# Graph convolution with batch norm: single rows in every third group, edge sums to the last half tile, and a batch norm put together from two parts

## Chip, cores and metric

One core of a Trainium2 chip. The metric is the device time of one execution in microseconds (us), lower is better.

## What is computed

```python
# x 3125x256, src/dst/rel 50000 (dst sorted), weight 8x256x256, all f32 / int32
all_h = jnp.einsum('ni,rio->nro', h, weight)
msg   = all_h[src, rel]
agg   = jax.ops.segment_sum(msg, dst, num_segments=3125)
mean  = jnp.mean(agg, axis=0)
var   = jnp.mean(jnp.square(agg - mean), axis=0)
out   = (agg - mean) * jax.lax.rsqrt(var + 1e-5) * gamma + beta
return layernorm(x + out)            # over the 256 features, eps 1e-5
```

## The kernel before

The order of the products is turned round: for each node and relation the rows of `x` at the sources are summed first, and the sum is multiplied with the relation's weight.

**Chunks.** The 50000 edges are 391 chunks of 128 (the last one short). GpSimd (POOL) gathers the 128 rows of one chunk with one indirect DMA into one of 16 slots of `rows` (`gather`, line 313), with the sources in `staged`, which ScalarE (ACT) fills four chunks at a time (`stage`, line 388). VectorE (DVE) builds a 0/1 matrix `select` of 8 relations x 16 nodes (line 571), two chunks ahead. TensorE (PE) multiplies the rows with it (`sum_chunk`, line 790: two matmuls, of 128 features each), and DVE adds the window of 16 nodes into `ring`, a ring of four node tiles in SBUF (`add_window`, line 577). An f32 matmul is two records of TensorE in the profile, each with a weight load (PEld) of its own; these are called passes below.

**Phases.** 16 chunks are one phase and finish one tile of 128 nodes. In the next phase PE puts the 32 matmuls of that tile's projection (`project`, line 755, `STEPS` = 32: 16 for each half `o` of the output features) between its chunks, two or three behind each (`steps_behind`). ACT copies both halves from PSUM to `agg_t` (line 391), clears the tile in the ring (line 435), and DVE takes batch norm statistics of it (line 546). At a phase's start DVE reads the 16 places of its windows into registers (line 599) and folds the ring's margin (lines 588 and 590). There are 23 phases in a loop, and a rest of 23 chunks (`REST`, k = 0 to 22) written out. In the rest PE projects tile 22 behind k = 2 to 11 and tile 23 behind k = 12 to 22, and tile 24, the last, after the margin fold, all 64 passes at a stretch.

**Single rows.** Of every four phases (`PERIOD` = 4, five periods, `LEFT` = 3 phases over) the last phase's last chunk is not gathered: SyncE (SP) reads its 128 sources into registers, 16 at a time (line 214), and issues one DMA of one row for each (line 218). It may start when the period before has been multiplied. The whole of `x` is loaded into `z` for the last stage (lines 277 and 278), on SP's queue too, ahead of the single rows and after slot 15 has been gathered for the first time.

**The end.** For each half of the features: statistics of the last two tiles, `bn_aggr` over 25 tiles' statistics (line 551), a square root on ACT, four small operations on DVE. Then ACT and POOL scale `agg_t`, PE turns it back, `x` is added, and a layer norm and the stores follow tile by tile.

A flag (`violations`) sends data that do not fit these assumptions (sorted, 16 nodes to a window, tiles finished by their chunk) to a general path; here it is 0. Waits are semaphores written by hand; each engine's order is the order of the code.

Of the kernel before, what the change touches and what calls it, by code (L numbers as in the profile page):

```python
# [30 lines left out]
P = 128  # L31
# [32 lines left out]
NODE_0 = PAD_TILES * P + SHIFT  # L64
BN_STEPS = 4
GROUP = 5
GROUPS = TILES // GROUP

# [11 lines left out]
def build(nc, x, src, dst, rel, weight, gamma, beta, out):  # L80
    with ExitStack() as ctx:
# [36 lines left out]
        stats = sb("stats", [P, HALVES, PAD_TILES + TILES, 6])  # L118
        bn = sb("bn", [P, HALVES, 2])
        bn_sd = sb("bn_sd", [P, HALVES])  # L120
        bn_rs = sb("bn_rs", [P, HALVES])
# [33 lines left out]
        flag_ready = sem("flag_ready")  # L155
        part_started = sem("part_started")
        first_staged = sem("first_staged")
        single_in = sem("single_in")
        sp_fetched = sem("sp_fetched")
        stage_loaded = [sem(f"stage_loaded{h}") for h in range(PARTS)]  # L160
# [18 lines left out]
        g_turned, g_shift = sem("g_turned"), sem("g_shift")  # L179
        g_projected, g_agg = sem("g_projected"), sem("g_agg")  # L180
        tail = sem("tail")
        bn_sd_ready, bn_ready = sem("bn_sd_ready"), sem("bn_ready")
# [72 lines left out]
        def _(sp):  # L255

            with nc.allow_non_contiguous_dma(reason="512 values"):
                sp.dma_start(staged[:, 0, :], src[0:PART * P].rearrange("(k e) -> e k", e=P)).then_inc(first_staged, 16)
            load_blocks(sp, dst_rows, dst, dst_in)
# [17 lines left out]
            sp.dma_start(z[:, 0:TILES - 1, :], x[0:full, :].rearrange("(t p) f -> p t f", p=P)).then_inc(x_in, 16)  # L277
            sp.dma_start(z[0:LAST_NODES, TILES - 1, :], x[full:NODES, :]).then_inc(x_in, 16)  # L278

# [3 lines left out]
            with sp.If(bad < 1):  # L283
                with sp.Fori(0, PERIODS) as j:

                    sp.wait_ge(multiplied, (j * PERIOD + 1) * PHASE)
                    for first in range(0, SP_ROWS, ROW_LOAD):
                        fetch_rows(sp, mybir.EngineType.SP, j, first, ROW_LOAD, sp_fetched)

# [13 lines left out]
        def _(pool):  # L303
# [17 lines left out]


            pool.wait_ge(first_staged, 16)
            gather_part(0, PART)
            for h in range(1, PARTS):
# [48 lines left out]
        def _(act):  # L374
# [15 lines left out]
            def copy_agg(o, column, count, done):  # L390
                act.activation(agg_t[:, o, bass.ds(column, count)], proj[:, o, 0:count], ACT.Copy).then_inc(done, 1)  # L391

            act.wait_ge(first_staged, 16)
            act.sem_inc(stage_loaded[0], 1)
# [25 lines left out]
            with act.If(bad < 1):  # L420
                def stage_next(i, h):

                    act.wait_ge(multiplied, (i + 1) * PHASE + (h + 1) * PART)
                    stage(h, (i + 1) * PHASE + h * PART)

                with act.Fori(0, PHASES) as i:
                    for h in range(PARTS):
                        stage_next(i, h)
                        if h == 1:
                            act.wait_ge(projected[0], i + 1)  # L430
                            copy_agg(0, (i - 1 + PAD_TILES) * P, P, agg_copied[0])
# [3 lines left out]
                    act.activation(ring[:, :, :, bass.ds(((i + RING_TILES - 1) & (RING_TILES - 1)) * P, P)],  # L435
                                   zeros[:, None, None, :].to_broadcast([P, HALVES, RELS, P]),
                                   ACT.Copy).then_inc(tile_cleared, 1)
                for n in range(PARTS, -(-REST // PART)):
# [45 lines left out]
        def _(dve):  # L484
            steps = [0]

            def then(ins):
# [22 lines left out]
                                   float((TILES - 1) * P), ALU.is_ge, ALU.mult))  # L510
            then(dve.tensor_tensor(bounds[:, 0, :], bounds[:, 1, :], chunk_no[:, 2, :], ALU.max))
            then(dve.tensor_scalar(bounds[:, 0, :], bounds[:, 0, :], float(-SHIFT), None, ALU.add))
            then(dve.tensor_scalar(bounds[:, 1, :], chunk_no[:, 3, :],
                                   float((RING_TILES - 2) * P - WINDOW - SHIFT), None, ALU.add))
            then(dve.memset(z[:, TILES - 1, :], 0.0))
            dve.sem_inc(padded, 1)
# [30 lines left out]

            def batch_norm(h):

                dve.wait_ge(tail, bn_step(h, 1))  # L550
                dve.bn_aggr(bn[:, h, :], stats[:, h, PAD_TILES:, :].rearrange("p t s -> p (t s)")).then_inc(tail, 1)
                dve.wait_ge(bn_sd_ready, h + 1)
# [10 lines left out]
            with dve.If(bad < 1):  # L563
# [56 lines left out]
                for k in range(REST):  # L620
# [18 lines left out]
                fold_margin(PHASES, CHUNKS)  # L639
                for o in range(HALVES):  # L640
                    for slot in (TILES, TILES + 1):
                        dve.wait_ge(agg_copied[o], slot + 1)
                        last = measure(o, slot, slot * P, P)
                    last.then_inc(tail, 1)
                    if o == 0:
                        batch_norm(0)
            with dve.Else():
# [22 lines left out]
                for o in range(HALVES):  # L670

                    measure(o, PAD_TILES, NODE_0, P - SHIFT).then_inc(tail, 1)
                    if o == 0:
                        batch_norm(0)

            batch_norm(1)

# [56 lines left out]
        def _(pe):  # L734
# [9 lines left out]

            def project(at, steps, free, done):

                for n in steps:
                    o, m = n // (STEPS // 2), n % (STEPS // 2)  # L750
                    r, h = m // HALVES, m % HALVES
                    if m == 0:
                        pe.wait_ge(*free[o])
                        pe.wait_ge(weight_in, 16)
                    last = pe.matmul(proj[:, o, 0:P], w_sb[:, r, h, o * P:(o + 1) * P],  # L755
                                     ring[:, h, r, bass.ds(at, P)], start=(m == 0), stop=(m == STEPS // 2 - 1))
                    if m == STEPS // 2 - 1:
                        last.then_inc(done[o], 1)
# [21 lines left out]
            with pe.If(bad < 1):  # L780
                def sum_chunk(c, k, gathers, period=None):
                    if period is None:
                        pe.wait_ge(gathered[k], gathers * 16)
                    else:
                        pe.wait_ge(sp_fetched, (period + 1) * (SP_ROWS * 16))
                    pe.wait_ge(selected, c + 1)
                    pe.wait_ge(window_added, c + 1)
# [25 lines left out]
                for n in range(LEFT):  # L813
                    run_phase(PERIODS * PERIOD + n, PERIODS * (PERIOD - 1) + n + 1)
                start = LAST_AT + FOLD_LAG
                for k in range(REST):
                    c = PHASES * PHASE + k
                    last_slot = k % PHASE == PHASE - 1
                    sum_chunk(c, k % PHASE, PHASES - PERIODS + 1 if last_slot else PHASES + 1 + k // PHASE)
                    if k == FOLD_LAG:  # L820
                        pe.wait_ge(window_added, c - FOLD_LAG + SUM_SLOTS)
                    if FOLD_LAG <= k < start:
                        project((TILES - 3) % RING_TILES * P, steps_behind(k, FOLD_LAG, start),
                                [(agg_copied[o], PHASES + 1) for o in range(HALVES)], projected)
                    if k == start:
                        pe.wait_ge(window_added, c - FOLD_LAG + SUM_SLOTS)
                    if k >= start:
                        project((TILES - 2) % RING_TILES * P, steps_behind(k, start, REST),
                                [(agg_copied[o], PHASES + 2) for o in range(HALVES)], projected)
                pe.wait_ge(margin_folded, PHASES + 1)  # L830
                project((TILES - 1) % RING_TILES * P, range(STEPS),
                        [(agg_copied[o], PHASES + 3) for o in range(HALVES)], projected)
            with pe.Else():
# [72 lines left out]
```

## Time and profile before

| | |
|---|---|
| time, median of 3 runs | 532.94 us (532.45 to 533.86) |
| profiled execution: time, span | 533.82 us, 531.1 us |
| TensorE, TensorE weight load busy | 439.2 us, 410.9 us |
| GpSimd, VectorE, ScalarE busy | 376.1 us, 307.7 us, 100.3 us |
| mean granted TensorE clock | 0.945 |

Times inside the execution are microseconds from the start of its span. A busy share of an engine is an average over stages; what an engine waited for stands in the rows below.

### The profile page before, as it was taken

The numbers are of one execution on the slowest core, as the hardware profiler recorded it, in microseconds if no ns is written. First come the engines' busy times: TensorE is split into PE (matmuls) and PEld (weight loads), VectorE is DVE, ScalarE is ACT, GpSimd is POOL, SyncE is SP. The second block draws the span as 40 slices with busy tenths as digits, with TensorE's granted clock in tenths as the row PEclk, the third lists the DMA queues.
The fourth block names the chain that finished last, engine by engine and source line by source line (L and its number), as shares of the span: only waits on it lengthen the run. The fifth ranks groups of instructions, "written<-read, shape, count | busy, mean of one in ns | idle before, by whom it ended". The sixth has DMA issues, their size and how long they took to land.

```text
span 531.1 us, 13605 instructions
## 1 busy us (share of the span) xinstructions
PE 439.2 (83%) x3338; PEld 410.9 (77%) x3338; DVE 307.7 (58%) x1009; ACT 100.3 (19%) x210; POOL 376.1 (71%) x405
## 2 busy tenths in 40 slices
PE   2888985498888988988988988988988988899873
PEld 1887985498888887977877977977887977789762
DVE  7564663267665655655655555565655555455476
ACT  6021110111222012012022022022022022020155
POOL 6777777577777777777777777777777777777222
PEclk9999888699899989889999989899989999999988
DMA  8494333233333333333333333333333333333006
GB/s 246 121 313 140 109 111 104 83 108 108 105 110 103 111 104 108 109 104 109 104 109 108 104 111 103 108 107 105 111 102 108 106 103 109 102 108 105 14 16 227
DMA packets 30623, 60.77 MB, mean 114 GB/s; under 512 B 8117, under 2 KB 18246, under 8 KB 30582
## 3 DMA queue, kind: packets, MB, share of 16 engines
q0 software_dynamic: 18528, 50.57, 32.7%
q1 hardware_dynamic: 11640, 9.56, 5.8%
q8 instruction: 12, 0.20, 0.2%
q14 instruction: 29, 0.24, 0.1%
q10 hardware_dynamic: 414, 0.20, 0.1%
HBM read 57.10 MB, written 3.20 MB: 114 GB/s over the span
## 4 chain that ended last, share of the span: by engine, by line
PE 48%; issue 12%; POOL 12%; SPq 10%; DVE 8%; DVEq 5%; DMA 2%; ACT 1%; POOLq 0%; ACTq 0%
PE sums L790 26%; PE proj L755 22%; POOL rows L313 12%; SPq L218 7%; DVEq L599 3%; DVE ring L577 2%; SPq L214 2%; DVE ring L588 1%; DMA rows<-in_x,staged 1%; DVE ring L590 1%; DVE select L571 1%; SPq L278 1%; DVE ln_stats L689 1%; DVEq L588 1%; ACT z L479 1%
## 5 line engine op out<-in xcount | busy, mean ns | idle before, releaser
L313 POOL DMA_INDIRECT rows<-in_x,staged x386 | 367.0, 951 | 122.7 <-issue 112.8
L790 PE MATMUL sums<-select,rows 128*128 128x128 f32 x1544 | 260.4, 295 | 57.9 <-DVE select L571 33.7
L790 PEld LDWEIGHTS sums<-select,rows 128*128 128x128 f32 x1544 | 214.2, 202 | 82.2 <-DVE select L571 38.5
L577 DVE TENSOR_TENSOR ring<-ring,sums 128x256 f32 x391 | 164.8, 421 | 158.2 <-PE sums L790 153.7
L755 PE MATMUL proj<-ring,w_sb 128*128 128x128 f32 x1664 | 253.7, 284 | 0.7 <-DVE ring L590 0.7
L755 PEld LDWEIGHTS proj<-ring,w_sb 128*128 128x128 f32 x1664 | 225.0, 201 | 0.9 <-DVE ring L590 0.9
L571 DVE TENSOR_SCALAR select<-lattice,key 128x128 f32<-128x128 f32 x391 | 117.5, 301 | 9.2 <-DVE ring L590 5.8
L388 ACT ACTIVATE staged<-source 128x4 int32 (+1 forms) x97 | 19.7, 205 | 342.3 <-PE sums L790 342.2
L435 ACT ACTIVATE ring<-zeros 128x2048 f32 x23 | 43.9, 1911 | 0.0
L588 DVE TENSOR_TENSOR ring<-ring (+1 forms) x24 | 10.3, 428 | 39.4 <-issue 39.4
L391 ACT ACTIVATE agg_t<-proj 128x128 f32 (+1 forms) x52 | 14.4, 277 | 67.9 <-PE proj L755 67.9
L546 DVE BATCH_NORM_STATS2 stats<-agg_t (+2 forms) x56 | 13.4, 279 | 5.1 <-ACT agg_t L391 5.0
L369 POOL TENSOR_SCALAR z<-z,ln_rs,ln_shift 128x256 f32<-128x256 f32 x5 | 2.8, 559 | 16.2 <-DVE ln_shift L707 16.2
L790 PE MATMUL sums<-select,single_rows 128*128 128x128 f32 x20 | 3.6, 311 | 12.6 <-DMA single_rows<-in_x 12.6
L364 POOL TENSOR_SCALAR agg_t<-agg_t,bn_scale,bn_shift 128x640 f32<-128x640 f32 (+1 forms) x6 | 5.3, 897 | 10.9 <-DVE bn_shift L560 10.9
L790 PEld LDWEIGHTS sums<-select,single_rows 128*128 128x128 f32 x20 | 3.0, 218 | 12.8 <-issue 12.8
L882 PE MATMUL sums<-ident,agg_t 128*128 128x128 f32 x32 | 5.8, 291 | 4.1 <-DVEq L678 2.9
L882 PEld LDWEIGHTS sums<-ident,agg_t 128*128 128x128 f32 x32 | 4.0, 148 | 4.7 <-issue 3.1
L590 DVE TENSOR_SCALAR ring<-zeros 128x256 f32 (+1 forms) x24 | 7.1, 295 | 0.8
L689 DVE BATCH_NORM_STATS2 ln_stats<-z 128x6 f32<-128x256 f32 x16 | 6.5, 407 | 1.7 <-PE proj L880 1.7
L684 DVE TENSOR_TENSOR z<-z,sums 128x256 f32<-128x256 f32 x16 | 6.5, 405 | 1.2 <-PE sums L882 1.2
L479 ACT ACTIVATE z<-z,ln_shift,ln_rs 128x256 f32<-128x256 f32 x10 | 5.8, 594 | 2.4 <-DVE ln_shift L707 2.4
(80 smaller groups left out, 72.5 us busy)
## 6 DMA issues: line engine op xcount, KB each, us to landing
single_rows<-in_x SPq DMA_DIRECT2D x640, 1.0 KB
rows<-in_x,staged POOLq DMA_INDIRECT x386, 2.8
z<-in_x SPq DMA_DIRECT2D x1, 3072.0 KB
w_sb<-in_L_gnn_weight SPq DMA_DIRECT2D x1, 2048.0 KB
out<-z SPq DMA_DIRECT2D x3, 640.0 KB
out<-z SPq DMA_DIRECT2D x1, 512.0 KB
out<-z SPq DMA_DIRECT2D x1, 384.0 KB
out<-z SPq DMA_DIRECT2D x1, 256.0 KB
```

The source lines that it names most:

```text
L218: eng.dma_start(single_rows[first + e:first + e + 1, :], x[bass.ds(sources[e], 1), :]).then_inc(done, 16)
L313: pool.indirect_dma_start(out=rows[0:edges, slot, :], out_offset=None, in_=x[:, :], in_offset=bass.IndirectOffsetOnAxis(ap=indices, axis=0 ...
L388: act.activation(staged[:, h, :], source[:, bass.ds(column, PART)], ACT.Copy).then_inc(stage_loaded[h], 1)
L391: act.activation(agg_t[:, o, bass.ds(column, count)], proj[:, o, 0:count], ACT.Copy).then_inc(done, 1)
L435: act.activation(ring[:, :, :, bass.ds(((i + RING_TILES - 1) & (RING_TILES - 1)) * P, P)], zeros[:, None, None, :].to_broadcast([P, HALVES ...
L546: return dve.bn_stats(stats[:, o, bass.ds(slot, 1), :], agg_t[:, o, bass.ds(column, count)])
L571: dve.tensor_scalar(select[:, k % SEL_SLOTS, :, :], lattice[:, :, :], key[:, bass.ds(c, 1)], None, ALU.is_equal).then_inc(selected, 1)
L577: dve.tensor_tensor(ring[:, :, :, bass.ds(at, WINDOW)], ring[:, :, :, bass.ds(at, WINDOW)], sums[:, k % SUM_SLOTS, 0:DIM].rearrange("p (h ...
L588: dve.tensor_tensor(to, to, of, ALU.add).then_inc(margin_added, 1)
L599: _, places = nc.values_load_multi_w_load_instructions(place[0:1, bass.ds(i * PHASE, PHASE)], engines=(mybir.EngineType.DVE,), min_val=0, ...
L755: last = pe.matmul(proj[:, o, 0:P], w_sb[:, r, h, o * P:(o + 1) * P], ring[:, h, r, bass.ds(at, P)], start=(m == 0), stop=(m == STEPS // 2 ...
L790: last = pe.matmul(sums[:, k % SUM_SLOTS, half], rows[:, k, half] if period is None else single_rows[:, half], select[:, k % SEL_SLOTS, :, ...
```

## The change

The diff has five parts.

1. `PERIOD` is 3: seven periods and two phases over, so seven chunks come as single rows. SP issues 96 rows of each, ACT the other 32, in blocks of four behind its `stage` in a period's first two phases.
2. SP issues the single rows of the first period first, and `x` after them.
3. The first chunk's sources come with a DMA of their own, so that the first gather waits for 128 numbers and not for 512.
4. In the rest PE projects tile 22 behind k = 1 to 9 and tile 23 behind k = 11 to 18. Tile 24 is projected in two parts of 64 nodes: the first behind k = 19 to 22, the second after the last window. The margin is folded at k = 8. A fourth bound guards the new part.
5. The statistics of tiles 0 to 23 are aggregated before the last projection has ended; with the last tile's 6 numbers they make 12, over which the last `bn_aggr` goes in place of 150.

```diff
-LAST_AT = 10
-PERIOD = 4
+LAST_AT, HALF_AT = 9, 17
+HALF_TILE = P // 2
+REST_STEPS = [(1, 10), (LAST_AT + 2, HALF_AT + 2), (HALF_AT + 2, None)]
+PERIOD = 3
-SP_ROWS, ROW_LOAD = 128, 16
+SP_ROWS, ROW_LOAD = 96, 16
+ACT_ROWS, ACT_BLOCK = P - SP_ROWS, 4
...
-                sp.dma_start(staged[:, 0, :], src[0:PART * P].rearrange("(k e) -> e k", e=P)).then_inc(first_staged, 16)
+                sp.dma_start(staged[:, 0, 0:1], src[0:P].rearrange("(k e) -> e k", e=P)).then_inc(chunk_0_staged, 16)
+                sp.dma_start(staged[:, 0, 1:PART],
+                             src[P:PART * P].rearrange("(k e) -> e k", e=P)).then_inc(first_staged, 16)
...
-            sp.wait_ge(gathered[PHASE - 1], 16)
-            sp.wait_ge(padded, 2)
...
-                with sp.Fori(0, PERIODS) as j:
-
-                    sp.wait_ge(multiplied, (j * PERIOD + 1) * PHASE)
+                def fetch_chunk(j):
                     for first in range(0, SP_ROWS, ROW_LOAD):
                         fetch_rows(sp, mybir.EngineType.SP, j, first, ROW_LOAD, sp_fetched)
+
+                fetch_chunk(0)
+                load_x()
+                with sp.Fori(1, PERIODS) as j:
+
+                    sp.wait_ge(multiplied, (j * PERIOD + 1) * PHASE)
+                    fetch_chunk(j)
...
-                with act.Fori(0, PHASES) as i:
+                def run_phase(i, j=None, first=0):
                     for h in range(PARTS):
                         stage_next(i, h)
+                        if j is not None and first + h * ACT_BLOCK < ACT_ROWS:
+
+                            fetch_rows(act, mybir.EngineType.Activation, j, SP_ROWS + first + h * ACT_BLOCK, ACT_BLOCK, act_fetched)
...
+                    if k == LAST_AT - 1:
+                        fold_margin(PHASES, c + 1)
+
                 for o in range(HALVES):
-                    for slot in (TILES, TILES + 1):
-                        dve.wait_ge(agg_copied[o], slot + 1)
-                        last = measure(o, slot, slot * P, P)
-                    last.then_inc(tail, 1)
+                    dve.wait_ge(agg_copied[o], TILES + 1)
+                    measure(o, TILES, TILES * P, P).then_inc(before_measured, 1)
+                for o in range(HALVES):
+                    dve.wait_ge(before_measured, o + 1)
+                    dve.bn_aggr(bn_before[:, o, :], stats[:, o, PAD_TILES:TILES + 1, :].rearrange("p t s -> p (t s)")
+                                ).then_inc(before_aggregated, 1)
...
+                for o in range(HALVES):
+                    dve.wait_ge(agg_copied[o], TILES + 2)
+                    dve.bn_stats(bn_parts[:, o, 3 * BN_PIECES:], agg_t[:, o, (TILES + 1) * P:(TILES + 2) * P]
+                                 ).then_inc(tail, 1)
...
+                    batch_norm(o, bn_parts[:, o, :])
...
+                    if k >= half:
+                        project((TILES - 1) % RING_TILES * P, steps_behind(k, half, REST), last_free, projected,
+                                slice(0, HALF_TILE))
+                pe.wait_ge(window_added, CHUNKS + SUM_SLOTS)
+                project((TILES - 1) % RING_TILES * P, range(STEPS), last_free, projected, slice(HALF_TILE, P))
```

TensorE's instructions at the end of the rest, before: the last four chunks (two matmuls of `sums` each, with three projection matmuls of tile 23 behind each), and with the last of them the last tile's 32.

```order
L790 MATMUL sums<-select,rows 128x128 x2
L755 MATMUL proj<-ring,w_sb 128x128 x3
L790 MATMUL sums<-select,rows 128x128 x2
L755 MATMUL proj<-ring,w_sb 128x128 x3
L790 MATMUL sums<-select,rows 128x128 x2
L755 MATMUL proj<-ring,w_sb 128x128 x3
L790 MATMUL sums<-select,rows 128x128 x2
L755 MATMUL proj<-ring,w_sb 128x128 x35
```

The same place in the changed kernel, with the last chunk of tile 23's projection ahead of it.

```order
L843 MATMUL sums<-select,rows 128x128 x2
L806 MATMUL proj<-ring,w_sb 128x128 x4
L843 MATMUL sums<-select,rows 128x128 x2
L806 MATMUL proj<-ring,w_sb 128x64 x8
L843 MATMUL sums<-select,rows 128x128 x2
L806 MATMUL proj<-ring,w_sb 128x64 x8
L843 MATMUL sums<-select,rows 128x128 x2
L806 MATMUL proj<-ring,w_sb 128x64 x8
L843 MATMUL sums<-select,rows 128x128 x2
L806 MATMUL proj<-ring,w_sb 128x64 x40
```

Tile 24's 32 matmuls of 128 columns have become 64 of 64 columns, 32 of them behind the last four chunks, eight behind each.

ScalarE's instructions in a phase's first half, before: staging of two groups of sources, then the copy of the projection's first half.

```order
L388 ACTIVATE staged<-source 128x4
L423 REGISTER_ALU
L388 ISA
L388 ACTIVATE staged<-source 128x4
L391 ISA
L391 ACTIVATE agg_t<-proj 128x128
```

The same place in the changed kernel, in the first phase of a period (`L223` reads sources into registers, `L227` issues a row).

```order
L410 ACTIVATE staged<-source 128x4
L223 ISA
L223 TENSOR_LOAD single_src
L227 ISA
L227 DMA single_rows<-in_x 1x256
L227 ISA
L227 DMA single_rows<-in_x 1x256
L227 ISA
L227 DMA single_rows<-in_x 1x256
L227 ISA
L227 DMA single_rows<-in_x 1x256
L446 REGISTER_ALU
```

A load of sources and four row DMAs now stand behind each of the eight stagings of a period's first two phases, ahead of what ACT does next.

## Rows read from the trace of the kernel before

**Rows 1.** Waits of GpSimd, whole span: us in total, times, longest us

```profile
POOL rows L313 <- issue: 112.8, 370, 0.4
POOL rows L313 <- ACT staged L388: 7.6, 15, 3.3
```

**Rows 2.** Groups of GpSimd's gathers, 4 to 98.4 us, then 104.4 to 491 us

```profile
L313 POOL DMA_INDIRECT rows<-in_x,staged x75 | 71.8, 957 | 24.9 <-issue 22.2 <-DMA staged<-in_src 2.3 <-ACT staged L388 0.3
...
L313 POOL DMA_INDIRECT rows<-in_x,staged x309 | 293.2, 949 | 94.2 <-issue 90.3 <-ACT staged L388 4.0
```

**Rows 3.** Timeline of TensorE in the rest, chunks k = 11, 12 and 22

```profile
480.72 0.71 PE L790 MATMUL sums<-select,rows 128*128 128x128 f32 x4 [0.91 <-DMA rows<-in_x,staged]
481.27 1.06 PE L755 MATMUL proj<-ring,w_sb 128*128 128x128 f32 x8
482.17 0.61 PE L790 MATMUL sums<-select,rows 128*128 128x128 f32 x4
...
493.39 0.61 PE L790 MATMUL sums<-select,rows 128*128 128x128 f32 x4
493.84 0.83 PE L755 MATMUL proj<-ring,w_sb 128*128 128x128 f32 x6
495.40 7.41 PE L755 MATMUL proj<-ring,w_sb 128*128 128x128 f32 x64 [0.72 <-DVE ring L590]
```

**Rows 4.** Timeline, stretches of 0.1 us from 480.70 on: weight loads, then matmuls

```profile
480.72 0.19 PEld L790 LDWEIGHTS sums<-select,rows 128*128 128x128 f32 x1 [1.10 <-DMA rows<-in_x,staged]
480.72 0.30 PEld L790 LDWEIGHTS sums<-select,rows 128*128 128x128 f32 x2 [1.10 <-DMA rows<-in_x,staged]
480.72 0.41 PEld L790 LDWEIGHTS sums<-select,rows 128*128 128x128 f32 x3 [1.10 <-DMA rows<-in_x,staged]
480.72 0.38 PE L790 MATMUL sums<-select,rows 128*128 128x128 f32 x1 [0.91 <-DMA rows<-in_x,staged]
480.72 0.49 PE L790 MATMUL sums<-select,rows 128*128 128x128 f32 x2 [0.91 <-DMA rows<-in_x,staged]
```

**Rows 5.** Timeline, start of the execution: start us, us, engine, instruction

```profile
0.73 0.46 SPq L258 DMA_DIRECT2D staged<-in_src  x1
4.11 1.16 POOL L313 DMA_INDIRECT rows<-in_x,staged  x1 [2.31 <-DMA staged<-in_src]
5.58 0.94 POOL L313 DMA_INDIRECT rows<-in_x,staged  x1 [0.31 <-issue]
10.94 0.14 DVE L538 TENSOR_SCALAR violations<-bounds 1x1 int32<-1x1 f32 x1
27.33 4.87 SPq L278 DMA_DIRECT2D z<-in_x  x1
```

**Rows 6.** Chain that ended last, landings: the first sources, the rows of k = 11

```profile
0.73 3.09 DMA staged<-in_src
...
476.85 3.83 DMA rows<-in_x,staged
```

**Rows 7.** Timeline around the first chunk of single rows

```profile
97.49 0.95 POOL L313 DMA_INDIRECT rows<-in_x,staged  x1 [0.30 <-issue]
99.41 1.20 PE L790 MATMUL sums<-select,single_rows 128*128 128x128 f32 x4 [12.63 <-DMA single_rows<-in_x]
100.72 0.20 ACT L388 ACTIVATE staged<-source 128x4 int32 x1 [16.97 <-PE sums L790]
101.73 0.94 POOL L313 DMA_INDIRECT rows<-in_x,staged  x1 [3.30 <-ACT staged L388]
```

**Rows 8.** Timeline of GpSimd's last gather

```profile
490.61 0.91 POOL L313 DMA_INDIRECT rows<-in_x,staged  x1 [0.30 <-issue]
```

**Rows 9.** Chain that ended last, SP's register loads and a row's landing: start us, us

```profile
32.33 0.49 SPq L282
...
33.56 1.00 SPq L214
...
42.31 1.15 SPq L214
...
90.48 1.15 SPq L214
...
97.94 1.24 DMA single_rows<-in_x
```

**Rows 10.** Timeline of ScalarE and VectorE around one phase's end

```profile
208.64 0.20 ACT L388 ACTIVATE staged<-source 128x4 int32 x1 [4.85 <-PE sums L790]
209.33 0.28 ACT L391 ACTIVATE agg_t<-proj 128x128 f32 x1 [0.48 <-PE proj L755]
215.13 0.48 DVE L546 BATCH_NORM_STATS2 stats<-agg_t  x2
```

**Rows 11.** Groups of VectorE: bn_aggr over 150 numbers and over 6

```profile
L551 DVE BATCH_NORM_AGGREGATE bn<-stats 128x2 f32<-128x150 f32 x2 | 1.7, 832 | 0.1
L695 DVE BATCH_NORM_AGGREGATE ln<-ln_stats 128x2 f32<-128x6 f32 x25 | 2.3, 155 | 0.3
```

**Rows 12.** Windows: stretch, its us, busy us of PE, PEld, DVE, ACT, POOL, granted clock, DMA share, GB/s

```profile
89.90:103.50 13.60, 4.09 (x18) 3.92 (x18) 1.02 (x3) 1.69 (x3) 8.08 (x9) 0.50 0.28 82
188.90:192.30 3.40, 1.63 (x11) 1.23 (x10) 1.39 (x5) 2.15 (x2) 2.49 (x3) 1.00 0.38 118
192.30:195.70 3.40, 3.40 (x17) 3.40 (x17) 2.19 (x9) 0.20 (x1) 2.78 (x3) 0.50 0.38 109
495.40:502.80 7.40, 7.40 (x64) 7.21 (x64) 2.26 (x8) 1.39 (x3) 0.86 (x1) 1.00 0.01 2
```

More of the change, by code:

```diff
@@ L65 @@
 BN_STEPS = 4
+BN_PIECES = 2
 GROUP = 5
@@ L119, in build @@
         bn = sb("bn", [P, HALVES, 2])
+        bn_before = sb("bn_before", [P, HALVES, 2])
+        bn_parts = sb("bn_parts", [P, HALVES, 3 * BN_PIECES + 6])
         bn_sd = sb("bn_sd", [P, HALVES])
@@ L156, in build @@
         part_started = sem("part_started")
+        chunk_0_staged = sem("chunk_0_staged")
         first_staged = sem("first_staged")
         single_in = sem("single_in")
-        sp_fetched = sem("sp_fetched")
+        sp_fetched, act_fetched = sem("sp_fetched"), sem("act_fetched")
         stage_loaded = [sem(f"stage_loaded{h}") for h in range(PARTS)]
@@ L180, in build @@
         g_projected, g_agg = sem("g_projected"), sem("g_agg")
+        before_measured, before_aggregated = sem("before_measured"), sem("before_aggregated")
+        before_packed = sem("before_packed")
         tail = sem("tail")
@@ L274, in _, with load_x @@
             full = (TILES - 1) * P
-            sp.wait_ge(gathered[PHASE - 1], 16)
-            sp.wait_ge(padded, 2)
-            sp.dma_start(z[:, 0:TILES - 1, :], x[0:full, :].rearrange("(t p) f -> p t f", p=P)).then_inc(x_in, 16)
-            sp.dma_start(z[0:LAST_NODES, TILES - 1, :], x[full:NODES, :]).then_inc(x_in, 16)
+            def load_x():
+                sp.wait_ge(padded, 2)
+                sp.dma_start(z[:, 0:TILES - 1, :], x[0:full, :].rearrange("(t p) f -> p t f", p=P)).then_inc(x_in, 16)
+                sp.dma_start(z[0:LAST_NODES, TILES - 1, :], x[full:NODES, :]).then_inc(x_in, 16)
             sp.wait_ge(single_in, 16)
@@ L283, in _ @@
             with sp.If(bad < 1):
-                with sp.Fori(0, PERIODS) as j:
-                    sp.wait_ge(multiplied, (j * PERIOD + 1) * PHASE)
+                def fetch_chunk(j):
                     for first in range(0, SP_ROWS, ROW_LOAD):
                         fetch_rows(sp, mybir.EngineType.SP, j, first, ROW_LOAD, sp_fetched)
+                fetch_chunk(0)
[3 more added lines that the diff above has]
+                    fetch_chunk(j)
+            with sp.Else():
+                load_x()
             for first, end in SETS:
@@ L320, in gather_part @@
                     gather(h * PART + k, staged[0:edges, h, k:k + 1], gathered[h * PART + k], edges)
+            pool.wait_ge(chunk_0_staged, 16)
+            gather(0, staged[:, 0, 0:1], gathered[0])
             pool.wait_ge(first_staged, 16)
-            gather_part(0, PART)
+            for k in range(1, PART):
+                gather(k, staged[:, 0, k:k + 1], gathered[k])
             for h in range(1, PARTS):
@@ L391, in copy_agg @@
                 act.activation(agg_t[:, o, bass.ds(column, count)], proj[:, o, 0:count], ACT.Copy).then_inc(done, 1)
+            act.wait_ge(chunk_0_staged, 16)
             act.wait_ge(first_staged, 16)
@@ L437, in _ @@
                                    ACT.Copy).then_inc(tile_cleared, 1)
+                act.wait_ge(single_in, 16)
+                with act.Fori(0, PERIODS) as j:
+                    for n in range(PERIOD):
+                        run_phase(j * PERIOD + n, j, n * PARTS * ACT_BLOCK)
+                for n in range(LEFT):
+                    run_phase(PERIODS * PERIOD + n)
                 for n in range(PARTS, -(-REST // PART)):
@@ L511, in _ @@
             then(dve.tensor_tensor(bounds[:, 0, :], bounds[:, 1, :], chunk_no[:, 2, :], ALU.max))
+            then(dve.tensor_scalar(bounds[:, 1, :], chunk_no[:, 0, :], float(PHASES * PHASE + HALF_AT),
+                                   float((TILES - 1) * P + HALF_TILE), ALU.is_ge, ALU.mult))
+            then(dve.tensor_tensor(bounds[:, 0, :], bounds[:, 0, :], bounds[:, 1, :], ALU.max))
             then(dve.tensor_scalar(bounds[:, 0, :], bounds[:, 0, :], float(-SHIFT), None, ALU.add))
@@ L514, in _ @@
                                    float((RING_TILES - 2) * P - WINDOW - SHIFT), None, ALU.add))
+            for n in range(BN_PIECES):
+                dve.memset(bn_parts[:, :, 3 * n], float((NODES - P + n) // BN_PIECES)).then_inc(before_packed, 1)
             then(dve.memset(z[:, TILES - 1, :], 0.0))
@@ L546, in measure, with batch_norm @@
                 return dve.bn_stats(stats[:, o, bass.ds(slot, 1), :], agg_t[:, o, bass.ds(column, count)])
-            def batch_norm(h):
+            def batch_norm(h, measured):
                 dve.wait_ge(tail, bn_step(h, 1))
-                dve.bn_aggr(bn[:, h, :], stats[:, h, PAD_TILES:, :].rearrange("p t s -> p (t s)")).then_inc(tail, 1)
+                dve.bn_aggr(bn[:, h, :], measured).then_inc(tail, 1)
                 dve.wait_ge(bn_sd_ready, h + 1)
@@ L743, in steps_behind, with project @@
                 return range(a * STEPS // (end - first), b * STEPS // (end - first))
-            def project(at, steps, free, done):
+            def project(at, steps, free, done, columns=slice(0, P)):
                 for n in steps:
@@ L754, in project @@
                         pe.wait_ge(weight_in, 16)
-                    last = pe.matmul(proj[:, o, 0:P], w_sb[:, r, h, o * P:(o + 1) * P],
-                                     ring[:, h, r, bass.ds(at, P)], start=(m == 0), stop=(m == STEPS // 2 - 1))
-                    if m == STEPS // 2 - 1:
+                    count = columns.stop - columns.start
+                    last = pe.matmul(proj[:, o, columns], w_sb[:, r, h, o * P:(o + 1) * P],
+                                     ring[:, h, r, bass.ds(at + columns.start, count)],
+                                     start=(m == 0), stop=(m == STEPS // 2 - 1))
+                    if m == STEPS // 2 - 1 and columns.stop == P:
                         last.then_inc(done[o], 1)
@@ L785, in sum_chunk @@
                         pe.wait_ge(sp_fetched, (period + 1) * (SP_ROWS * 16))
+                        pe.wait_ge(act_fetched, (period + 1) * (ACT_ROWS * 16))
                     pe.wait_ge(selected, c + 1)
@@ L814, in _ @@
                     run_phase(PERIODS * PERIOD + n, PERIODS * (PERIOD - 1) + n + 1)
-                start = LAST_AT + FOLD_LAG
                 for k in range(REST):
@@ L819, in _ @@
                     sum_chunk(c, k % PHASE, PHASES - PERIODS + 1 if last_slot else PHASES + 1 + k // PHASE)
[L820 to L823, printed above, removed]
+                    (t22, t22_end), (t23, t23_end), (half, _) = REST_STEPS
+                    last_free = [(agg_copied[o], PHASES + 3) for o in range(HALVES)]
+                    if k == t22:
+                        pe.wait_ge(window_added, PHASES * PHASE + SUM_SLOTS)
+                    if t22 <= k < t22_end:
+                        project((TILES - 3) % RING_TILES * P, steps_behind(k, t22, t22_end),
                                 [(agg_copied[o], PHASES + 1) for o in range(HALVES)], projected)
[L825 to L828, printed above, removed]
+                    if k == t23:
+                        pe.wait_ge(window_added, PHASES * PHASE + LAST_AT + SUM_SLOTS)
+                    if t23 <= k < t23_end:
+                        project((TILES - 2) % RING_TILES * P, steps_behind(k, t23, t23_end),
                                 [(agg_copied[o], PHASES + 2) for o in range(HALVES)], projected)
-                pe.wait_ge(margin_folded, PHASES + 1)
-                project((TILES - 1) % RING_TILES * P, range(STEPS),
-                        [(agg_copied[o], PHASES + 3) for o in range(HALVES)], projected)
+                    if k == half:
+                        pe.wait_ge(margin_folded, PHASES + 1)
+                        pe.wait_ge(window_added, PHASES * PHASE + HALF_AT + SUM_SLOTS)
+                    if k >= half:
[3 more added lines that the diff above has]
+                project((TILES - 1) % RING_TILES * P, range(STEPS), last_free, projected, slice(HALF_TILE, P))
             with pe.Else():
```

13 lines of the change are left out of this document (8 added, 5 removed).

## Prediction

> **What bounds the kernel now.** TensorE has the most busy time on the page (439.2 of 531.1 us), so I first read whom the engines wait for. GpSimd's waits show 370 of its gathers held up by nothing that another engine does [rows 1]: it issues one gather after another, 0.95 us busy and 0.30 us between them. Its groups give the rate: 309 gathers in 387.4 us, 1.254 us each, and the first 75 at (71.8 + 22.2 + 0.3) / 75 = 1.257 us [rows 2]. A phase of 16 gathers is 20.1 us. TensorE's phase is 64 + 64 passes; the last projection runs 64 passes in 7.41 us, and without the first one, 0.38 us, that is 0.1116 us a pass [rows 3, 4]: 14.3 us a phase at full clock. So GpSimd sets the rate, and TensorE follows it and waits.
>
> Three places stand outside that rate. One: the first gather starts at 4.11 us, after its sources' DMA [rows 5, 6]. Two: at the first chunk of single rows TensorE waits 12.63 us. GpSimd runs on until its 16 slots are full and then stands 3.30 us, 3.0 us more than it does between any two gathers [rows 7]. So it bears a TensorE that is late by 12.6 - 3.3 = 9.3 us. Three: the last gather starts at 490.61 us [rows 8]; TensorE starts the last chunk at 493.39 us, starts the last tile at 495.40 and ends it at 502.81 us [rows 3], 12.2 us behind the last gather's start. From there the chain is batch norm, layer norm and stores, 28.3 us, which the change leaves alone but for `bn_aggr`.
>
> **What each part costs or gives.** Negative is earlier.
>
> *Two gathers fewer.* 384 for 386, at 1.254 us: **-2.5 us**. It counts in full, since nothing else holds GpSimd. In return SP and ACT issue 896 rows for 640. SP takes (90.48 - 42.31) / 6 = 8.03 us for a load of 16 sources and 16 rows [rows 9]. Six such groups are 48.2 us, against 47 gathers x 1.254 = 58.9 us in a period: hidden, with 10 us to spare.
>
> *Single rows ahead of `x`.* Before, SP came to them at 33.56 us, behind a load of `x` at 27.33 that held its queue for 4.87 us [rows 5, 9]. Now it starts behind the flag (10.94 + 0.14 us [rows 5]) and a register load (1.2 us, as from 32.33 to 33.56 [rows 9]): at about 12.4. Six groups later it is 60.6, and the last row lands 1.24 us on [rows 9], at about 62. The 48th chunk is due behind the 47th, gathered at 3.5 + 46 x 1.257 = 61.3 and landed some 3 us later, at 64. Even 9.3 us late would cost GpSimd nothing. The stall goes: **-3.0 us**. `x`, now issued at 61, is hidden under the next period's 10 us to spare.
>
> *ACT's rows.* A block is a load (1.15 us at most) and four rows at (8.03 - 1.15) / 16 = 0.43 us: 2.9 us. Behind it on ACT stand a copy of the projection, at 209.33, and the ring's clearing. DVE takes its statistics of the copy at 215.13 [rows 10], so with 2.9 us more it has 2.6 us left. GpSimd has its 9.3 us. Nothing.
>
> *First chunk's own DMA.* The DMA took 3.09 us from 0.73 [rows 6]. At worst a quarter of the numbers takes as long: nothing. At best it is like a landed single row, 1.24 us; but the second gather (5.58 us before) then waits for the other three chunks' DMA, which can't land before 3.82 us and is issued some 0.3 us later, so it starts at 4.4 and the gain is at most 1.2. I take the middle, **-0.6 us**.
>
> Together the last gather starts 6.1 us earlier, at 484.5 us.
>
> *The rest and the last tile.* Ahead of k = 11 stand 8 passes more than before, 0.9 us, which the wait for its rows (0.91 us) takes in [rows 3]. That chunk's gather starts 11 x 1.254 = 13.8 us ahead of the last one, and landed 3.83 us after its start before, the last chunk's 2.8 us after [rows 3, 6, 8]; I take 3.3. From there TensorE has, without a pause: k = 11 to 18 with 4 + 8 passes each, 96 x 0.1116 = 10.7 us (gathers: 10.0 us); 16 passes for the sums of k = 19 to 22, 1.8 us; and 128 passes of 64 columns, 64 of them before the loop ends and 64 after. A last latency of 0.2 us is added. The trace has no pass of full weights with 64 columns. Below it is bounded by half a pass, 0.056 us, if the columns set the time, above by a whole one, 0.1116, if the weight load does. I read it from the start of a burst [rows 4]: the first matmul alone lasts 0.38 us, where a later one ends 0.11 us after the one before and lasts 0.61 - 3 x 0.1116 = 0.275 [rows 3]. The extra 0.105 us is its own weight load, hidden behind no matmul. The weight loads end at 0.19, 0.30 and 0.41 us, 0.11 apart, though the second had no matmul to wait for but the first. So a weight load takes about as long as 128 columns do, and 64 columns save next to nothing: I take 0.109.
>
> The Trainium skill (TensorE: Matmul & The Clock Gate, LDWEIGHTS) says that a weight load takes its columns over 1.2 in ns, 107 ns for 128, and by that the 128 passes are 13.7 us. By the same page's section on the back-to-back issue gap matmuls of up to 64 columns come some 25 ns apart, two for an f32 pass, and by that they would be 6.4 us. The trace's burst agrees with the first.
>
> 128 x 0.109 = 14.0 us. The end of TensorE lies at -13.8 + 3.3 + 10.7 + 1.8 + 14.0 + 0.2 = 16.2 us behind the last gather's start, where it was 12.2: **+4.0 us** (3.5 with a landing of 2.8, 4.5 with 3.8). What was hidden in the gathers' time is not: the last four chunks have 20 passes each, 2.2 us, for 1.25 us of gather, and the second half costs as much as the whole tile did. The fold and the wait for the last window (0.72 us and what lies ahead of it), which stood in the open, are covered now; that is in the sum.
>
> *Batch norm.* `bn_aggr` takes 0.832 us over 150 numbers and 0.155 over 6 [rows 11], 0.0047 for each further one: 0.18 over 12. One of the two lies on the path, behind TensorE's last pass: **-0.65 us**. The earlier aggregation (two of 0.83 us and four small ones, some 3 us) lies under the last 64 passes, 7.0 us.
>
> Sum: -2.5 - 3.0 - 0.6 + 4.0 - 0.65 = -2.75 us, against the profiled execution's 533.82 us: 531.1. That execution lies 0.88 us above the median of 532.94, so the forecast is **530.2 us**. About 0.3%, 1.6 us, is what a measurement of this kernel tells from no change.
>
> **Rivals.**
> *Half-wide passes at half price.* 128 x 0.056 = 7.2 us in place of 14.0: TensorE ends 9.4 us behind the last gather, and the kernel is at 523.4 us. For it: the columns are halved. Against it: the 0.11 us between weight loads. 0.13.
>
> *The clock falls in the last half (other side).* The granted clock was 1.0 from 188.9 to 192.3 with TensorE busy 1.63 of 3.4 us, and 0.50 (1.2 for 2.4 GHz) in the 3.4 us that followed; it was 0.50 too in the long wait. In the last projection, busy throughout, it stayed at 1.0 [rows 12]. A pass of 64 columns fills the array half of its time, while its weight load stands in the open. If that counts as idle, the last 64 passes take up to 7.0 us more: 537.2 us. It ends slower once over 4.4 us of the 7.0 come. The Trainium skill (same page, the section on the HAM clock gate) says that the clock is set by how busy TensorE has been. Which half-filled passes are, no row shows: 0.15, half of it slower.
>
> *The change doesn't do what it says:* single rows still over 9.3 us late. That needs 0.1 us more for each of 96 rows and as much again; the stall's 3.0 us stay, and the time is 533.2 us. 0.03.
>
> *TensorE is behind from the start of the rest.* A phase's gap can bring 3.4 us at 0.50 [rows 12]. At 12 passes a chunk it can't catch up, so 1.7 us stay in the sum: 531.9 us. 0.14.
>
> **Numbers.** The forecast has 0.55, its own range 528.4 to 531.9. Faster by over 0.3% (below 531.3): 0.46 of it, the half price 0.13, and 0.06 of the last rival: 0.65. Slower (above 534.5): 0.08 of the clock, and 0.04 for two of the costs together: 0.12. The rest, 0.23, is within 0.3%. The range takes in the half price and part of the clock: 523.3 to 533.8 us.
>
> **What would show it.** The last gather at about 484.5 us, 384 of them, no wait above 0.4 us on the way. No wait for single rows over some 2 us, also with ACT's part. In the rest, weight loads of the 64-column matmuls 0.107 to 0.11 us apart: a half tile of 64 passes in 7.0 us; at 3.6 us I am wrong by 6.9 us. TensorE's last pass 16.2 us behind the last gather. `bn_aggr` at 0.18 us. A granted clock of 1.0 over the last 27 us; 0.50 there is the rival. A wait of GpSimd for ACT in the first two phases of a period would show that ACT's rows are not free.

## Result and the profile after

The changed kernel takes 530.18 us (median of 6 runs, 529.11 to 530.85), the kernel before 533.73 us beside it; the ratio is 0.9931, 95% interval 0.991 to 0.9952: a small gain, but clear of none. The forecast was 530.2 us. Its profiled execution has a span of 527.3 us for 531.1; it is the fastest of the six (529.11 us), and the six spans go up to 529.0.

GpSimd's waits in the changed kernel (us in total, times, longest), SP's wait for the sources of the single rows, and the group of GpSimd's gathers:

```profile
POOL rows L332 <- issue: 112.2, 368, 0.3
POOL rows L332 <- ACT staged L410: 4.6, 15, 0.3
SPq L294 <- DMA single_src<-in_src: 3.3, 1, 3.3
...
L332 POOL DMA_INDIRECT rows<-in_x,staged x384 | 364.3, 949 | 118.3 <-issue 112.2 <-ACT staged L410 4.6 <-DMA staged<-in_src 1.6
```

Between gathers no wait is longer than 0.3 us: the one of 3.30 us [rows 1, 7] is gone. The timeline at the start, at the first single chunk, and at the last gather:

```profile
3.37 1.17 POOL L332 DMA_INDIRECT rows<-in_x,staged  x1 [1.58 <-DMA staged<-in_src]
...
16.98 46.61 SPq L227 DMA_DIRECT2D single_rows<-in_x  x96
...
65.52 0.68 PE L843 MATMUL sums<-select,single_rows 128*128 128x128 f32 x4
...
71.30 0.68 PE L843 MATMUL sums<-select,rows 128*128 128x128 f32 x4 [3.98 <-DMA rows<-in_x,staged]
...
483.53 0.91 POOL L332 DMA_INDIRECT rows<-in_x,staged  x1 [0.30 <-issue]
```

The first gather starts 0.74 us earlier [rows 5], the last one 7.1 us earlier [rows 8]. TensorE no longer waits for single rows; it waits 3.98 us once for gathered rows while `x`, issued from 63.64 us on, is being loaded, and no gather of GpSimd waits over 0.3 us for that. TensorE at the end of the rest, the last three chunks:

```profile
485.63 0.66 PE L843 MATMUL sums<-select,rows 128*128 128x128 f32 x4
486.13 1.90 PE L806 MATMUL proj<-ring,w_sb 128*128 128x64 f32 x16
487.87 0.66 PE L843 MATMUL sums<-select,rows 128*128 128x128 f32 x4
488.37 1.90 PE L806 MATMUL proj<-ring,w_sb 128*128 128x64 f32 x16
490.10 0.66 PE L843 MATMUL sums<-select,rows 128*128 128x128 f32 x4
490.60 9.04 PE L806 MATMUL proj<-ring,w_sb 128*128 128x64 f32 x80
```

From one chunk to the next are 2.23 us, 20 passes of 0.1117 us, whether they have 128 columns or 64 (before, a chunk here had 10 passes and came with its gather, 1.25 us). The last pass ends at 499.64 us, 16.1 us behind the last gather's start, where it was 12.2. Two narrow stretches show the weight loads (end of each at 484.01 + 0.30 and 484.12 + 0.30, 0.11 us apart), one the clock (columns as in [rows 12]), and the groups of VectorE the aggregations:

```profile
484.01 0.30 PEld L806 LDWEIGHTS proj<-ring,w_sb 128*128 128x128 f32 x2
484.12 0.30 PEld L806 LDWEIGHTS proj<-ring,w_sb 128*128 128x128 f32 x2
...
491.00:499.00 8.00, 8.00 (x74) 8.00 (x74) 3.49 (x13) 1.38 (x3) 0.77 (x1) 1.00 0.02 4
...
L685 DVE BATCH_NORM_AGGREGATE bn_before<-stats 128x2 f32<-128x144 f32 x2 | 1.4, 766 | 0.0
L590 DVE BATCH_NORM_AGGREGATE bn<-bn_parts 128x2 f32<-128x12 f32 x2 | 0.4, 209 | 0.1
```

The granted clock was 1.00 in that stretch, and the last `bn_aggr` fell from 0.832 [rows 11] to 0.209 us.

### The profile page after: what moved, and what is told of

Its sections match the earlier page's. It is cut to its first block, busy times and chain, and to the rows that moved or that the text cites. A ratio compares the mean times of both kernels' runs of the same rounds, so it can differ in the third digit from the quotient of the medians.

```text
span 527.3 us, 14984 instructions
## 1 busy us (share of the span) xinstructions
PE 442.7 (84%) x3402; PEld 412.5 (78%) x3402; DVE 313.4 (59%) x1017; ACT 100.2 (19%) x211; POOL 373.4 (71%) x403
## 4 chain that ended last, share of the span: by engine, by line
PE 55%; POOL 12%; DVE 11%; issue 11%; DVEq 7%; DMA 2%; ACT 1%; POOLq 0%; ACTq 0%
PE sums L843 30%; PE proj L806 24%; POOL rows L332 12%; DVEq L638 4%; DVE ring L616 3%; DMA rows<-in_x,staged 2%; DVE select L610 1%; DVE ring L627 1%; DVE ring L629 1%; DVEq L627 1%; DVE ln_stats L739 1%; ACT z L512 1%; DVE z L734 1%; DVEq L616 0%; DVEq L637 0%
## 5 line engine op out<-in xcount | busy, mean ns | idle before, releaser
L843 PE MATMUL sums<-select,rows 128*128 128x128 f32 x1536 | 257.0, 293 | 64.0 <-DVE select L610 35.0
L843 PEld LDWEIGHTS sums<-select,rows 128*128 128x128 f32 x1536 | 209.5, 199 | 90.7 <-DVE select L610 44.2
L806 PE MATMUL proj<-ring,w_sb 128*128 (+2 forms) x1728 | 257.0, 281 | 0.0
L806 PEld LDWEIGHTS proj<-ring,w_sb 128*128 128x128 f32 x1728 | 228.6, 198 | 0.0
L610 DVE TENSOR_SCALAR select<-lattice,key 128x128 f32<-128x128 f32 x391 | 123.8, 317 | 9.2 <-DVE ring L629 5.6
L461 ACT ACTIVATE ring<-zeros 128x2048 f32 (+1 forms) x23 | 43.9, 1910 | 0.0
L391 POOL TENSOR_SCALAR z<-z,ln_rs,ln_shift 128x256 f32<-128x256 f32 x5 | 2.7, 554 | 16.1 <-DVE ln_shift L757 16.1
L788 PE MATMUL turned<-ident,src_f 128*128 128x128 f32 (+1 forms) x4 | 1.1, 390 | 5.2 <-ACT src_f L404 5.2
L933 PE MATMUL proj<-z,ident 128*128 128x256 f32 x10 | 4.0, 487 | 1.4 <-ACT z L512 1.4
```

Of the source, the lines that this page charges most:

```text
L610: dve.tensor_scalar(select[:, k % SEL_SLOTS, :, :], lattice[:, :, :], key[:, bass.ds(c, 1)], None, ALU.is_equal).then_inc(selected, 1)
L806: last = pe.matmul(proj[:, o, columns], w_sb[:, r, h, o * P:(o + 1) * P], ring[:, h, r, bass.ds(at + columns.start, count)], start=(m == 0 ...
L843: last = pe.matmul(sums[:, k % SUM_SLOTS, half], rows[:, k, half] if period is None else single_rows[:, half], select[:, k % SEL_SLOTS, :, ...
```

## Experiments

Each starts from the changed kernel unless it says otherwise. Where a kernel ran several times, its median is told with its ratio to the kernel before, which ran beside it. Experiments 2, 3, 6 and 7 are one execution each and have no interval.

**1. The last tile in one part again.** Tile 23 goes behind k = 11 to 22, and the part of tile 24 behind k = 19 to 22 is gone, with its waits.

```diff
-REST_STEPS = [(1, 10), (LAST_AT + 2, HALF_AT + 2), (HALF_AT + 2, None)]
+REST_STEPS = [(1, 10), (LAST_AT + 2, CHUNKS - PHASES * PHASE), (None, None)]
...
-                project((TILES - 1) % RING_TILES * P, range(STEPS), last_free, projected, slice(HALF_TILE, P))
+                project((TILES - 1) % RING_TILES * P, range(STEPS), last_free, projected)
```

> The changed kernel with its last tile projected in one part of 128 nodes after the last window, as before; the fold stays at k = 8, tile 23 goes behind k = 11 to 22. Theory (a pass costs its weight load, so halves of a tile cost as much as the tile): 64 passes, 7.1 us, fewer on TensorE in the rest; the last pass ends about 11.5 us behind the last gather's start in place of 16.1, and the kernel takes 525.6 us, 4.6 us less than the changed kernel's 530.2. Rival (the early half is hidden under the gathers, and the second half is the shorter way): 2 to 3.5 us more than the changed kernel, 532 to 534 us.

525.8 us, ratio 0.9825 (0.9802 to 0.9847). The last gather stands where it stood, and the last pass ends at 494.96 us, 11.4 us behind it:

```profile
483.59 0.91 POOL L332 DMA_INDIRECT rows<-in_x,staged  x1 [0.30 <-issue]
...
486.76 8.20 PE L806 MATMUL proj<-ring,w_sb 128*128 128x128 f32 x70
```

So the split of the tile costs 4.4 us by the two medians and 4.7 by the last passes (5.7 by the two ratios), and this version beats both kernels. The forecast was 4.6.

**2. Weight loads of 64 columns in the last part.** It leaves out half of the output features of those 64 nodes.

```diff
-                    last = pe.matmul(proj[:, o, columns], w_sb[:, r, h, o * P:(o + 1) * P],
+                    last = pe.matmul(proj[0:outs, o, columns], w_sb[:, r, h, o * P:o * P + outs],
```

> The changed kernel, but the second half of the last tile is projected to 64 of each 128 output features only, so that each weight load has 64 columns for 64 moving columns; the other 64 features of those nodes are left out. Theory (the weight load sets a pass of 64 columns at 0.1117 us): the pass falls to about 0.056 to 0.06 us, the last 64 passes take 3.7 us for 7.1, the span is 3.4 us shorter than the changed kernel's 527.3. Rival (a fixed cost of an f32 pass of 0.11 us, whatever its columns): no change of the pass, span 527 to 528 us.

The same 80 records (16 with full loads, 64 with half ones), the clock while the 64 ran, ACT behind the last pass, and the clock after it:

```profile
491.90 5.77 PE L806 MATMUL proj<-ring,w_sb 128*128 128x64 f32 x80
...
493.90:497.60 3.70, 3.70 (x64) 3.63 (x63) 1.63 (x9) 0.57 (x2) 0.00 (x0) 1.00 0.04 9
...
497.89 0.81 ACT L430 ACTIVATE agg_t<-agg_t,bn_shift,bn_scale 128x512 f32<-128x512 f32 x1 [0.81 <-DVE bn_shift L599]
498.61 0.26 ACT L413 ACTIVATE agg_t<-proj 128x128 f32<-128x128 f32 x1
...
500.00:507.00 7.00, 5.51 (x21) 5.14 (x22) 3.60 (x10) 2.29 (x4) 3.25 (x4) 0.51 0.02 4
```

9.04 us became 5.77: a pass is (5.77 - 16 x 0.1117 - 0.2) / 64 = 0.059 us. The mechanism is shown: with the same moving columns, half the weight columns make half the pass. My 3.4 us for the span were wrong; it is 526.9 for 527.3, in one execution. TensorE came to these passes 1.3 us later (491.90 for 490.60), since the same gathers ran longer here: the last one starts at 484.61 us for 483.53. The batch norm's two halves, now 1.8 us of matmuls apart, stood in each other's way: the last pass ended at 497.67 us, but in ACT's order the scaling of the first half stands ahead of the copy of the second, and that copy started only at 498.61. So PE's next work came 3.82 us behind its last pass and not 2.96. And the clock was 0.51 from 500 to 507 us, where it was 0.76 in the changed kernel.

**3. `x` ahead of the first single rows.**

```diff
-                fetch_chunk(0)
-                load_x()
+                sp.wait_ge(gathered[PHASE - 1], 16)
+                load_x()
+                fetch_chunk(0)
```

> The changed kernel with the load of x put back ahead of the first period's single rows, behind slot 15's gather. Theory: SP comes to its 96 rows at about 33 us and is done with them at 33.6 + 48 + 1.2 = 83 us, 17 us behind the 65.5 us at which TensorE wants them; GpSimd bears some 9.3 of these and stands about 8 us once; time about 538 us. Rival (the stall of before came with 128 rows on one queue, not with the order): 96 rows are quick enough, GpSimd stands under 1 us, time as the changed kernel's, 530.

538.48 us. TensorE's and GpSimd's waits:

```profile
PE sums L844 <- DMA single_rows<-in_x: 14.6, 1, 14.6
POOL rows L333 <- ACT staged L411: 13.7, 17, 7.4
```

The rival is out: the stall comes back with 96 rows, at 7.4 us for a wait of 14.6. GpSimd bore 7.2 us here, where it was 9.3 before.

**4. Period of four.** The diff is `PERIOD = 4` for 3.

> The changed kernel with PERIOD back at 4 (five chunks of single rows, all else as changed). Theory: two gathers of 1.254 us more on GpSimd and nothing else: 2.5 us above the changed kernel, 532.7 us. Rival (the gain of the gathers is smaller, since each single chunk makes TensorE catch up): 0 to 1 us above it, or below it.

533.73 us, ratio 0.9986 (0.9973 to 0.9998), 0.0055 or 2.9 us above the changed kernel's ratio. Even the near ends of the two intervals are 0.0021 or 1.1 us apart, just above the rival's 1 us. The last gather starts at 487.18 us for 483.53, which is 1.1 us more than two gathers; the same gathers varied by that much between two executions in experiment 2.

**5 and 6. Single rows in every second phase; SP alone.** Five is experiment 1's kernel with these numbers, with the sources of the single rows loaded ahead of gamma and beta, and with `x` after the loop:

```diff
-PERIOD = 3
+PERIOD = 2
-SP_ROWS, ROW_LOAD = 96, 16
-ACT_ROWS, ACT_BLOCK = P - SP_ROWS, 4
+SP_ROWS, ROW_LOAD = 72, 18
+ACT_ROWS, ACT_BLOCK = P - SP_ROWS, 8
```

> The first experiment's kernel with single rows in every second phase: 11 such chunks, SP issues 72 rows of each and ACT 56 in seven blocks of 8; x is loaded after the last single rows, and their sources ahead of gamma and beta. Theory (GpSimd's gathers are the rate, all else has room): 380 gathers for 384, 5.0 us less than 525.8, 520.8 us. Rival (ACT is full: four blocks of 4.0 us and 3.2 us of its own work are 19.2 us in a phase of 19.4; or SP's 36 us against 38.9 leave nothing for a late start): TensorE waits for single rows or DVE for ACT, GpSimd stands, 525 us or more.

Six is the changed kernel with `SP_ROWS` = 128, so that ACT issues none, and without TensorE's wait for ACT's rows.

> The changed kernel with all 128 single rows of a period issued by SP, none by ACT, PERIOD 3. Theory (SP must keep up with the gathers): 128 rows take 8 x 8.03 = 64 us and 1.2 us to land, against 58.9 us of gathers in a period, and the next start waits for the chunk; each of seven periods falls some 7 us further behind, less the 9.3 us that GpSimd bears once: about 565 us, with GpSimd standing in nearly every period. Rival (rows were never near the bound, ACT's share is ornament): within 1 us of the changed kernel, 530 us.

581.49 us (ratio 1.0903, 1.0876 to 1.0931), and 588.98 us. TensorE's waits in five, then in six:

```profile
PE sums L843 <- DMA single_rows<-in_x: 94.7, 11, 10.0
```

```profile
PE sums L842 <- DMA single_rows<-in_x: 100.0, 7, 17.5
...
81.21 1.19 PE L842 MATMUL sums<-select,single_rows 128*128 128x128 f32 x4 [13.21 <-DMA single_rows<-in_x]
...
150.89 1.19 PE L842 MATMUL sums<-select,single_rows 128*128 128x128 f32 x4 [17.47 <-DMA single_rows<-in_x]
...
217.47 1.19 PE L842 MATMUL sums<-select,single_rows 128*128 128x128 f32 x4 [13.62 <-DMA single_rows<-in_x]
```

In six, 66.6 us lie between these two single chunks where 47 gathers need 58.9; over the last five periods it is 66.4, or 7.5 us a period, for my 7. The theory holds, and its 565 us was too low at the start: SP began at 17.59 us, so the first single chunk came 15.7 us late (81.21 for 65.52 us), and with `x` ahead of its rows the second came 10.8 us further behind. The last gather starts 56.0 us later than in the changed kernel, and TensorE, late into the rest, ends 19.8 us behind it and not 16.1; together that is the span's 59.8 us.

In five, my theory's 520.8 us is missed by 61, and the rival holds: the rows are late. Single chunks came 44.0 us apart in the mean, where 31 gathers need 38.9. There the load of 18 sources was the surprise, in the chain that ended last:

```profile
191.86 1.55 SPq L223
...
200.92 3.86 SPq L223
...
212.42 1.55 SPq L223
```

**8. Experiment 5 with loads of 12** (`ROW_LOAD` = 12 for 18).

> The kernel with single rows in every second phase again (72 rows by SP, 56 by ACT), but SP reads its sources 12 at a time, not 18. In the run before a load of 18 took 1.55 and 3.86 us by turns, where one of 16 takes 1.15, and SP needed 44.2 us from one single chunk to the next against 38.9 us of gathers. Theory (those loads alone made SP late): six loads of at most 1.15 us, 72 rows at 0.41 and some 2.7 us of landing and restart are 39.1 us or a little less, so the lateness stays at some 8 us, inside the 9.3 that GpSimd bears: 521 to 525 us. Rival (ACT, whose four blocks of 4.25 us and own 3.2 us are 20.2 us in a phase of 19.4, is the one that makes the rows late): the wait for single rows stays over 5 us a period and the time over 550 us.

537.92 us, ratio 1.0044 (1.0009 to 1.0079). The loads were most of it, 44 of the 56 us between experiments 1 and 5, but not all: five single chunks stand from 136.03 to 296.03 us, 40.0 us apart, against 38.9 of gathers. ACT is last now: before the one at 136.03 its last block of rows is issued up to 134.48, while SP, done with its rows, waits 3.5 us in a period for the chunk (35.1 us in 10):

```profile
131.27 3.21 ACTq L227 DMA_DIRECT2D single_rows<-in_x  x8
...
SPq L223 <- PE sums L843: 35.1, 10, 4.1
```

The time lies above the theory's 521 to 525 us and below the rival's 550. Neither stands as written; with 72 rows on SP and 56 on ACT, period two is past what the two issue in time.

**7. 32 moving columns in the last part.** It leaves out the last 32 nodes; the edit is `slice(HALF_TILE, HALF_TILE + 32)`, with the signal of the last matmul moved to it.

> The changed kernel, but the second part of the last tile's projection takes 32 moving columns in place of 64, under full weight loads of 128 columns; the last 32 nodes are left out. Theory (the weight load sets the pass): still 0.1117 us a pass, the last 64 passes 7.1 us, span 527 to 528 us. Rival (64 moving columns happened to be as dear as the load, and both count): under 0.10 us a pass, over 0.7 us less.

532.69 us, span 530.9, slower than with 64, and outside what either side forecast. The 80 records (the first 16 of them with 64 columns), then two stretches:

```profile
490.92 12.67 PE L806 MATMUL proj<-ring,w_sb 128*128 128x64 f32 x80
...
490.90:495.90 5.00, 5.00 (x47) 5.00 (x46) 2.42 (x7) 0.00 (x0) 0.00 (x0) 0.99 0.00 0
495.90:503.50 7.60, 7.60 (x37) 7.55 (x36) 1.17 (x6) 1.38 (x3) 3.55 (x4) 0.50 0.01 4
```

For 5 us the passes run as the theory has it, 47 records in 5.00 us as 74 in 8.00 with 64 columns, so narrower columns buy nothing. Then the granted clock falls to 0.50 (1.2 GHz), though TensorE's records leave no gap, and is still there at the last pass: the 80 records take 12.67 us for 9.04, 3.6 us more. That is what my clock rival named, seen in one execution with 32 columns. The other profiles that end on full loads with 64 columns (experiments 3, 4, 6 and 9) all have the 9.04 us of the changed kernel.

**9. First sources and batch norm as before.** One DMA for the first four chunks' sources, nothing aggregated ahead, and:

```diff
-                    batch_norm(o, bn_parts[:, o, :])
+                    batch_norm(o, stats[:, o, PAD_TILES:, :].rearrange("p t s -> p (t s)"))
```

> The changed kernel with two parts undone: the first four chunks' sources come in one DMA again, and batch norm's last bn_aggr goes over all 150 numbers, with nothing aggregated ahead. Theory (both lie on the path in full): the first gather starts at 4.1 us in place of 3.37, the last bn_aggr takes 0.83 us in place of 0.21, together 1.4 us more than the changed kernel's 530.2, 531.6 us. Rival (the later first gather is lost in waits further on, or the earlier aggregation costs VectorE what it saves): 0 to 0.5 us more.

531.01 us, ratio 0.9956 (0.9938 to 0.9975), 0.0025 or 1.3 us above the changed kernel's. The first gather starts at 4.11 us and `bn_aggr` takes 832 ns. The intervals of the two ratios overlap, so the times alone don't tell the forecast 1.4 us from none. The profiles do: the last gather starts 0.61 us later (484.14 us), and batch norm's last step on DVE starts 2.80 us behind TensorE's last pass, for 2.25 in the changed kernel, together 1.2 us.

## Why the prediction was right

- **Gathers, and what comes before them.** -6.1 us was forecast for the last gather, -7.1 measured. The stall of 3.0 went (and experiment 3 brings it back, larger). The first gather gave 0.74 for 0.6. Two gathers are 2.5 us; experiment 4 has 2.9. The rest of the difference, 0.8 us, is in the mean step: 480.16 / 383 = 1.2537 us, where before it was (486.50 - 3.0) / 385 = 1.2558. The change is not its cause: the mean gather takes 951 ns in the profiles of the kernel before and of experiments 2 and 4, and 948 or 949 in those of the changed kernel and of experiments 1, 3, 7 and 9, and experiment 2 has the changed kernel's gathers to the last. Why it varies stays open.
- **SP's start.** The step on the single rows missed: they began at 16.98 us, not 12.4, mostly since the sum put the wait for their sources at nothing, and SP waits 3.3 us for them. The last row was issued at 63.6 us, not 60.6, and the chunk was multiplied at 65.52 without a wait. With the 1.24 us of landing [rows 9] that left some 0.7 us before TensorE would have waited, and behind it what GpSimd bears; experiment 3 shows that as 7.2 us and not always the 9.3 that the prediction counts on.
- **ACT's rows.** 2.3 us a block for 2.9 (a load of four sources takes 0.48 us, for which 1.15 was the bound), hidden as said. What was not said is how near the queues are to their end: experiments 5, 6 and 8.
- **Rest and last tile.** +4.0 forecast, +3.9 measured. A pass of 64 columns is 0.1117 us; I took 0.109, 0.3 us too little over the 128. TensorE came to k = 11 some 2.9 us behind the start of that chunk's gather and not 3.3, and the two cancel. Experiment 2 shows the weight load as the pass's cause, experiment 1 gives the price. The Trainium skill (TensorE: Matmul & The Clock Gate, LDWEIGHTS) puts a weight load at its columns over 1.2 in ns, by estimate 107 ns for 128 columns. The 0.11 us between weight loads here agree. The Trainium skill's 25 ns spacing for up to 64 columns (same page, Back-to-back issue gap) is met by no pass here; the measured 0.1117 us decide.
- **Batch norm.** 0.62 us for 0.65. It lay on the path: batch norm's last step on DVE starts 2.25 us behind TensorE's last pass, where it was 2.80, and from that pass to the end of the span are 27.7 us for 28.3.
- **The rivals.** Half price: excluded by the 0.1117 us. The clock: 1.00 to the end of the last pass here; experiment 7 shows it fall with matmuls of 32 columns. TensorE late into the rest: the granted clock was 1.00 from 457 to 500 us, and no stretch at 0.50 fell there.

The sum of the terms with their measured sizes is -0.74 - 2.5 - 3.0 - 0.8 + 3.9 - 0.6 = -3.7 us, the span's difference 3.8. It closes for these two executions; the 0.8 us in it is not the change's, and the changed kernel's profile is the fastest of its six, 1.1 us below their median. The profiled execution of before lay 0.1 us above its later median of 533.73, not 0.88 above, so part of the hit on 530.2 is luck: -2.75 was forecast, about -3.6 came. (Two slips of the prediction's sums change nothing: the start of the single rows adds up to 12.3 us, and half-price passes would be 6.8 us off, not 6.9.)

## What to carry to other kernels

Count f32 matmuls by their weight loads: where each has new weights of 128 columns, fewer moving columns (64 and 32 here) make it no shorter, so work cut in halves costs its weights twice. Start work early only if its engine has that time: here 64 passes were put under gathers that had no room for them, and taking the split out gave 4.4 us, more than the whole change with it (3.6). A stall at a fetched operand is read in two numbers, how late it is and how much lateness the buffers bear; what is above that is time.

## What the hardware showed

- A register load of sources takes 0.48 us for 4 and 0.72 for 8 on ACT's queue, 0.91 for 12 and 1.14 for 16 on SP's (medians), but 1.55 and 3.86 us by turns for 18 (experiment 5). Why 18 is so dear stays open.
- The granted clock was 0.99 over the 5 us in which matmuls of 32 columns under full weight loads followed on those of 64, and 0.50 after them, with more of the same and no gap in TensorE's records (experiment 7, one execution). To the end of the last pass it stayed at 1.00 with 64 columns, and with 64 columns under loads of 64 (experiment 2).
- The mean of some 384 gathers was 951 ns in three profiles and 948 or 949 in five others, which moves the last gather by about 1 us; two of them, the changed kernel's and experiment 2's, have the same gathers.
